# A four-layer graph network on one core: a new steady order of the tensor engine's groups, longer lags, and start and end written out in orders of their own

### What does this kernel compute?

```python
def reference(x, adj, nodemask, ...):
    x = _layernorm(x + _L0_gnn_ref(x, adj, L0_gnn_W))        # "m": mean over neighbours, linear, relu
    x = _layernorm(x + _L1_gnn_ref(x, adj, Wq, Wk, Wv))      # "a": adj * exp(q k^T), normalised, times v
    x = _layernorm(x + _L2_gnn_ref(x, mask, adj, adj, ...))  # "h": 8 heads of 64, softmax + adj + exp(-adj)
    x = _layernorm(x + _L3_gnn_ref(x, adj, Wv, aw, Wk, bk))  # "k": transition matrix T, relu(sum_k T^k x Wk)
    return x
```

### Which lines change?

On every engine the common body is replaced by one function for each operation (`do_...(n)`, for the n-th pair), a list of calls for the start, a loop with an order of its own, and a list of calls for the end. In the loop, as in the start and the end, a wait names the operation that is waited for (a semaphore's count, or a marked instruction of `EDGE`), in place of `claim`. PSUM banks are assigned anew. The lags grow: on PE the layers m, a, h and k stood at 0, 1 to 2, 2 to 3 and 4, and stand at 0 to 1, 2 to 3, 3 to 5 and 6 (pairs are counted from 1 in the calls, so that do_mW0(t + 1) has lag 0). In the loop before, PE's fp32 groups were aXT; kXT S1 S0; aS; x2T; ksj T11 T10; T00 T01; PV1 PV0 kT, each set off by fp32r products; after, they are x2T T10; aS T01 kXT; T11 S0 S1 T00 ksj PV1 PV0; kT aXT. The start runs mW0 to the seventh pair and the layers a and h several pairs along before the loop begins at t = 7. The low parts of Wqkv, Wy01 and Wy2's main columns are made on POOL in place of DVE.

```diff
-    "tensor": {0: """mW0 mW1 mA0 mA1""",
-        1: """aXT aG aS aV""",
-        2: """aPV1 aPV0 x2T k0""",
-        3: """k1 q0 q1 S1 S0 v1 v0 T11 T10 T00 T01 PV1 PV0 out1 out0""",
-        4: """kXT y20 y21 ksj y011 y010 kT Ty0 Ty1 TT0 TT1"""},
...
-LAG = {op: lag for table in LAGS.values() for lag, ops in table.items() for op in ops.split()}
-DEPTH = {engine: max(table) for engine, table in LAGS.items()}
...
+BANK = {
+    "m0": 3, "m1": 4, "aXT": 5, "aG": 0, "aV": 5, "aS": 1, "aPV0": 2, "aPV1": 1, "x2T": 1, "k0": 7, "k1": 0, "q0": 3,
+    "q1": 5, "v0": 1, "v1": 6, "Se0": 5, "So0": 7, "Se1": 3, "So1": 4, "T00": 0, "T01": 6, "T10": 6, "T11": 6, "PV0": 0,
+    "PV1": 6, "out": 3, "kXT": 2, "y20": 1, "y21": 2, "y010": 2, "y011": 7, "ksj": 1, "kT": 6,
 }
...
+EDGE = {
+    ("mW1", 1): 1, ("mW1", 2): 2, ("aG", 1): 3, ("mA0", 2): 4, ("mW1", 3): 5, ("aPV0", 1): 6, ("aG", 2): 7, ("mW1", 4): 8,
+    ("k1", 1): 9, ("aPV0", 2): 10, ("v0", 1): 11, ("aG", 3): 12, ("mA0", 5): 13, ("T01", 1): 14, ("aG", 4): 15,
...
-        def program(engine, name, step, setup=None):
-
-            prologue = DEPTH[name] + 1
-            for t in range(prologue):
-                step(t)
-                if t == 0 and setup:
-                    setup()
-            with engine.Fori(prologue, pairs) as t:
-                step(t)
-            for t in range(pairs, pairs + DEPTH[name]):
-                step(t)
...
+            with sp.Fori(9, pairs) as t:
+                do_Lx0T(t); do_LadjT0(t); do_Lmask(t - 4); do_LadjT1(t - 3); do_Lx0(t - 1); do_Ladj2(t - 3); do_Ladj3(t - 6)
+                do_Sy(t - 8)
...
+            def low(pair, src, index, after):
+                pool.wait_ge(S["weights_hi"], WEIGHT[after])
+                return pool.tensor_tensor(pair[1][index], src, as_f32(pair[0][index]), ALU.subtract)
+
+            def loQ():
+                for c in range(C):
+                    last = low(Wqkv, wqkv_in[:, c, 0], (every, c, 0), "hiQ")
+                last.then_inc(S["weights_pool"], 1)
...
+            with pool.Fori(8, pairs) as t:
+                do_x2b(t - 4); do_aRs(t - 3); do_hRs(t - 5); do_x1b(t - 2); do_mR(t - 1); do_mXlo(t + 1); do_mAlo(t + 1)
+                do_gM(t - 3); do_aP(t - 2); do_mix(t - 3); do_exs(t - 2); do_aPlo(t - 2); do_kRs(t - 6)
...
+            def mark(instruction, edge):
+                if edge:
+                    instruction.then_inc(S["edge_pe"], 1)
...
-                if on("q0"):
-                    claim("q0")
-                    heads_qk("q0", 0, 0).then_inc(S["q0"], 1)
...
+            def do_mW0(n):
+                mean_weights(0).then_inc(S["mW0"], 1)
+
+            def do_mA0(n, edge=False):
+                pe.wait_ge(S["mL0"], n)
+                mark(product3(bank_of("m0")[:, 0:D + 2], part(adjm, every, 0), part(my, every, 0), skip=True), edge)
+
+            def do_mW1(n, edge=False):
+                pe.wait_ge(S["mXlo"], n)
+                mark(mean_weights(1), edge)
+
...
+            def do_k0(n):
+                pe.wait_ge(S["hXlo"], n)
+                heads_qk("k0", 1, 0).then_inc(S["k0"], 1)
+
+            def do_k1(n, edge=False):
+                mark(heads_qk("k1", 1, 1), edge)
+
+            def do_q0(n):
+                heads_qk("q0", 0, 0).then_inc(S["q0"], 1)
...
+            pe.wait_ge(S["weights_lo"], WEIGHT["loM"]); pe.wait_ge(S["mXlo"], 1); do_mW0(1)
+            pe.wait_ge(S["weights_lo"], WEIGHT["loM"]); do_mW1(1, edge=True); pA(); pe.wait_ge(S["mAlo"], 1); do_mA0(1)
+            pe.wait_ge(S["mL1"], 1); do_mA1(1); pCol(); pRow(); pe.wait_ge(S["mH1"], 1); pe.wait_ge(S["mXlo"], 2); do_mW0(2)
+            pe.wait_ge(S["ident"], 3); pe.wait_ge(S["edge_dve"], EDGE["mN", 1]); do_aXT(1); do_mW1(2, edge=True)
+            pe.wait_ge(S["weights_lo"], WEIGHT["loP"]); do_aG(1, edge=True); pe.wait_ge(S["mL1"], 2); pe.wait_ge(S["mAlo"], 2)
+            do_mA1(2); do_mA0(2, edge=True); pe.wait_ge(S["weights_lo"], WEIGHT["loV"]); pe.wait_ge(S["aXf"], 1); do_aV(1)
+            pe.wait_ge(S["aGT"], 1); do_aS(1); pe.wait_ge(S["mH1"], 2); pe.wait_ge(S["mXlo"], 3); do_mW0(3); do_mW1(3, edge=True)
+            pe.wait_ge(S["aVlo"], 1); pe.wait_ge(S["aPlo"], 1); do_aPV1(1); do_aPV0(1, edge=True)
+            pe.wait_ge(S["edge_dve"], EDGE["mN", 2]); do_aXT(2); do_mA0(3); pe.wait_ge(S["mL1"], 3); do_mA1(3)
+            do_aG(2, edge=True); pe.wait_ge(S["aXf"], 2); do_aV(2); pe.wait_ge(S["mH1"], 3); pe.wait_ge(S["mXlo"], 4); do_mW0(4)
+            do_x2T(1); do_mW1(4, edge=True); pe.wait_ge(S["hXlo"], 1); do_aS(2); pe.wait_ge(S["weights_pool"], WEIGHT["loK"])
+            do_k0(1); pe.wait_ge(S["mAlo"], 4); do_mA0(4); pe.wait_ge(S["weights_pool"], WEIGHT["loK"]); do_k1(1, edge=True)
+            pe.wait_ge(S["mL1"], 4); do_mA1(4); pe.wait_ge(S["weights_pool"], WEIGHT["loQ"]); do_q1(1); pe.wait_ge(S["aPlo"], 2)
...
+            with pe.Fori(7, pairs) as t:
+                pe.wait_ge(S["ev1"], t - 4); do_T10(t - 4); pe.wait_ge(S["aXf"], t - 2); do_aV(t - 2); do_mA0(t); do_mA1(t)
+                do_k0(t - 3); pe.wait_ge(S["aGT"], t - 2); do_k1(t - 3); do_aS(t - 2); pe.wait_ge(S["eT10"], t - 4); do_T01(t - 4)
+                do_kXT(t - 5); pe.wait_ge(S["aVlo"], t - 2); do_q1(t - 3); pe.wait_ge(S["mH1"], t); do_q0(t - 3)
+                pe.wait_ge(S["aEx"], t - 2); do_y20(t - 5); do_y21(t - 5); pe.wait_ge(S["eT01"], t - 4); do_T11(t - 4)
+                do_S0(t - 3); do_S1(t - 3); do_T00(t - 4); do_ksj(t - 5); do_PV1(t - 4); do_PV0(t - 4)
+                pe.wait_ge(S["kylo1"], t - 5); do_aPV0(t - 2); pe.wait_ge(S["x01"], t - 3); do_y011(t - 5)
+                pe.wait_ge(S["kz"], t - 5); do_aPV1(t - 2); pe.wait_ge(S["x11"], t - 3); do_mW1(t + 1); do_out1(t - 4)
+                do_out0(t - 4); do_kT(t - 5); do_aXT(t - 1); pe.wait_ge(S["aH1"], t - 2); do_y010(t - 5); do_v0(t - 3)
+                do_Ty1(t - 5); do_Ty0(t - 5); do_v1(t - 3); do_mW0(t + 1); do_aG(t - 1); do_TT1(t - 5); do_TT0(t - 5)
+                pe.wait_ge(S["ev0"], t - 3); do_x2T(t - 2)
...
+            do_kT(30); do_out0(31); do_Ty1(30); do_Ty0(30); do_v1(32); do_TT1(30); do_TT0(30); do_v0(32, edge=True); do_T00(32)
+            pe.wait_ge(S["ev1"], 32); do_T10(32); do_kXT(31); pe.wait_ge(S["eT10"], 32)
+            pe.wait_ge(S["edge_dve"], EDGE["M01", 32]); do_T01(32, edge=True); pe.wait_ge(S["kXlo"], 31); do_y21(31); do_y20(31)
+            pe.wait_ge(S["eT01"], 32); do_T11(32); do_PV0(32); do_PV1(32); do_ksj(31); do_y011(31); do_out1(32); do_out0(32)
+            do_kT(31); do_y010(31); do_Ty1(31); do_Ty0(31); do_TT1(31); do_TT0(31); do_kXT(32); do_y20(32); do_y21(32); do_ksj(32)
+            do_y011(32); do_kT(32); do_y010(32); do_Ty1(32); do_Ty0(32); do_TT1(32); do_TT0(32)
...
+            with act.Fori(8, pairs) as t:
+                do_kNm(t - 6); do_E10(t - 4); do_kThi(t - 6); do_aXhi(t - 2); do_mE1(t); do_E00(t - 4); do_k1hi1(t - 6)
+                do_k1hi0(t - 6); do_ev0(t - 4); do_ev1(t - 4); do_mE0(t); do_aXf(t - 2); do_hXhi(t - 3); do_mXhi(t + 1)
+                do_aGT(t - 2); do_E11(t - 4); do_aVhi(t - 2); do_mAhi(t + 1); do_aE(t - 2); do_eT10(t - 4); do_kXhi(t - 5)
+                do_ek0(t - 3); do_ek1(t - 3); do_aEx(t - 2); do_eq1(t - 3); do_eT01(t - 4); do_eq0(t - 3); do_kyhi0(t - 5)
+                do_kyhi1(t - 5); do_ex(t - 2); do_eT11(t - 4); do_aPhi(t - 2); do_eT00(t - 4); do_kz(t - 5); do_ohi1(t - 4)
+                do_ohi0(t - 4); do_E01(t - 3); do_yN(t - 6)
...
+            with dve.Fori(7, pairs) as t:
+                do_mN(t - 1); do_hN(t - 5); do_aVlo(t - 2); do_mH1(t); do_M00(t - 4); do_kXlo(t - 5); do_M11(t - 4); do_mH2(t)
+                do_kylo0(t - 5); do_ks(t - 5); do_kylo1(t - 5); do_x01(t - 3); do_x11(t - 3); do_x00(t - 3); do_x10(t - 3)
+                do_kE(t - 5); do_olo1(t - 4); do_olo0(t - 4); do_kW(t - 5); do_aH1(t - 2); do_M01(t - 3); do_hH1(t - 4)
+                do_kTlo(t - 5); do_aH2(t - 2); do_aXlo(t - 1); do_M10(t - 3); do_k1lo1(t - 5); do_k1lo0(t - 5); do_aN(t - 2)
+                do_hH2(t - 4); do_mL1(t + 1); do_aR(t - 1); do_mL0(t + 1); do_kH1(t - 5); do_hXlo(t - 2); do_kH2(t - 5)
```

More of the change, by code:

```diff
@@ L86 @@
[L86 to L89, removed]
@@ L96, in build @@
+LOADS = {"m": 1, "p": 3, "q": 2, "a": 2, "h": 3, "k": 2 * HOPS}
+def build(nc, x, xt, adj, adjt, mask, maskT, wm, wq, wk, wvT, bv, columns, wqkv, wout, bout, wkvT, kab, wk3, bk3_rows, out):
     pairs = x.shape[0] // G
-    def active(op, t):
-        return not isinstance(t, int) or 0 <= t - LAG[op] < pairs
     with ExitStack() as ctx:
@@ L248, in setup, with dWk @@
                 load_row("in_h", bout_bc[:], bout.unsqueeze(0))
+            def dWk():
                 for k in range(HOPS):
                     load_weight("in_k", wk3_in[:, k], wk3[k])
[L251 to L303, removed]
-                    gate()
-                    sp.dma_start(x0[:], xg[pair("Lx0")]).then_inc(S["Lx0"], 16)
@@ new lines, in low, with loK @@
+            def low(pair, src, index, after):
```

(183 more changed lines are left out.)

1524 lines of the change are left out of this document (726 added, 798 removed), and 19 rows, old and new, of tables (CLAIMED, EDGE, PRODUCTS).

### Where does the old version spend its time?

The page is one execution under the profiler, slowest core; times in us unless marked ns, Lnnn a source line. Parts: engine busy times, 40 slices in busy tenths (PEclk is TensorE's granted clock), DMA queues, the critical chain, the costliest instruction groups (busy, mean ns, idle before and its releaser), DMA issues.

```text
span 1140.5 us, 27652 instructions
## 1 busy us (share of the span) xinstructions
PE 1080.0 (95%) x8816; PEld 992.6 (87%) x8816; DVE 939.6 (82%) x3795; ACT 755.8 (66%) x2381; POOL 445.8 (39%) x746
## 2 busy tenths in 40 slices
PE   4497999999999999999999999999999999999994
PEld 4487999999999999999999999999999999999883
DVE  2667888888888888888888888888888888888763
ACT  2364777766667766666777766677766666777662
POOL 1453334443443444344333444433434344333211
PEclk8698999999999999999999999999999999999997
DMA  6111011111111111111111111111111111100000
GB/s 221 56 40 40 30 39 47 37 42 43 47 33 41 40 38 42 42 47 38 38 38 46 35 42 46 44 32 39 46 38 41 43 47 38 29 24 21 15 15 18
DMA packets 53674, 48.46 MB, mean 42 GB/s; under 512 B 13328, under 2 KB 49040, under 8 KB 53648
## 3 DMA queue, kind: packets, MB, share of 16 engines
q1 hardware_dynamic: 53648, 48.14, 14.2%
HBM read 39.73 MB, written 8.39 MB: 42 GB/s over the span
## 4 chain that ended last, share of the span: by engine, by line
PE 90%; DVE 5%; ACT 2%; issue 1%; DMA 0%; POOL 0%; SPq 0%; ACTq 0%; DVEq 0%; POOLq 0%
PE bank L416 23%; PE bank L418 22%; PE bank L417 22%; PE bank L519 5%; PE bank L535 5%; PE bank L526 5%; PE bank L487 4%; PE bank L637 2%; PE bank L655 1%; PE bank L687 1%; DMA work<-in_L_gnn_W 0%; DVE stats_k L1178 0%; DVE ksum L1159 0%; DVE msum L1053 0%; DVE h_k L1174 0%
## 5 line engine op out<-in xcount | busy, mean ns | idle before, releaser
L715 ACT ACTIVATE work<-bank 128x512 f32<-128x512 f32 x256 | 144.5, 622 | 9.5 <-PE bank L526 8.2
L416 PE MATMUL bank<-xT_h_hi,Wqkv_hi 128*128 128x256 f32 x512 | 149.8, 293 | 0.0
L418 PE MATMUL bank<-xT_h_hi,Wqkv_lo 128*128 128x256 f32 x512 | 144.1, 281 | 0.0
L417 PE MATMUL bank<-xT_h_lo,Wqkv_hi 128*128 128x256 f32 x512 | 143.9, 281 | 0.0
L388 POOL TENSOR_TENSOR ap<-ae,adj1T 128x256 f32<-128x256 f32 x32 | 23.6, 736 | 227.5 <-ACT ae L842 227.5
L782 ACT ACTIVATE work<-bank 128x512 f32<-128x512 f32 x32 | 19.2, 601 | 124.5 <-PE bank L418 124.5
L416 PE MATMUL bank<-Wy_hi,xT_k_hi 128*128 128x258 f32 (+1 forms) x256 | 94.5, 369 | 3.7 <-DVE xT_k_lo L988 1.5
L416 PEld LDWEIGHTS bank<-xT_h_hi,Wqkv_hi 128*128 128x128 f32 x512 | 96.6, 189 | 0.4 <-DVE xT_h_lo L1104 0.2
L417 PEld LDWEIGHTS bank<-xT_h_lo,Wqkv_hi 128*128 128x128 f32 x512 | 96.6, 189 | 0.0
L418 PEld LDWEIGHTS bank<-xT_h_hi,Wqkv_lo 128*128 128x128 f32 x512 | 96.5, 188 | 0.0
L418 PE MATMUL bank<-Wy_hi,xT_k_lo 128*128 128x258 f32 (+1 forms) x256 | 88.4, 345 | 0.0
(11 more groups left out here) (213 smaller groups left out, 4034.3 us busy)
## 6 DMA issues: line engine op xcount, KB each, us to landing
x0T<-in_x_T SPq DMA_DIRECT2D x32, 256.0 KB, 2.6
x<-in_x SPq DMA_DIRECT2D x32, 256.0 KB, 2.7
adj<-in_adj_rows SPq DMA_DIRECT2D x64, 128.0 KB, 2.0
out<-y SPq DMA_DIRECT2D x32, 256.0 KB, 2.2
adj0T<-in_adj_T SPq DMA_DIRECT2D x32, 128.0 KB, 2.2
adj1T<-in_adj_T SPq DMA_DIRECT2D x32, 128.0 KB, 2.0
work<-in_L_gnn_W_qkv SPq DMA_DIRECT2D x1, 1536.0 KB, 9.9
mrow<-in_nodemask SPq DMA_DIRECT2D x32, 32.0 KB, 2.4
```

Source lines behind the costliest of these rows:

```text
L416: pe.matmul(o, lhs[0], rhs[0], start=first, stop=False, skip_group_check=skip)
L417: pe.matmul(o, lhs[0], rhs[1], start=False, stop=False, skip_group_check=skip)
L418: return pe.matmul(o, lhs[1], rhs[0], start=False, stop=last, skip_group_check=skip)
L715: return act.activation(dst, src, ACT.Copy)
```

### How long did it take before?

| | |
|---|---|
| profiled execution, time | 1142.3 us |
| its span | 1140.5 us |
| PE busy | 1080.0 us (95%), 8816 matmuls |
| DVE busy | 939.6 us (82%) |
| ACT busy | 755.8 us (66%) |
| POOL busy | 445.8 us (39%) |
| share of PE in the chain that ended last | 90% |

### What was predicted before the run?

The tensor engine (PE) was taken to bound the kernel. Gains of 7 (loop) + 14 (start idle) + 2 (clock) + 3 (end) = 26 us, less some 3 us for new waits, gave 1119 us, range 1102 to 1137.

### Did it help?

Faster: a run takes 2.4% less time than it did.

The kernel after took 1115.09 us (median of 4 runs, 1112.09 to 1116.01) beside 1142.15 us for the kernel before: a ratio of 0.9756, 95% interval 0.9732 to 0.9781, 27 us less. Its profiled execution took 1115.77 us, with a span of 1113.7 us.

What follows compares the result with a forecast made beforehand.

Steps and rivals of the forecast that it cites:

- a net gain of 4: In the loop: about 7 us saved by fewer fp32/fp32r alternations, less some 3 us for new waits.
- The tensor engine bounds the loop, and the ends are where it idles: Middle: PE busy 939.43 of 940 us; idle 38.3 us in the first 100 us, 22.1 in the last 101.
- The start gives 14 us of idle time and 2 us through the clock: First 100 us: later pairs' mean layer fills holes, idle from 38 to about 24 us; 2 us from less low-clock time.
- the first 11 us: Start of the kernel, where weights arrive: the new start was said to be unable to fill this time.
- The end gives 3 us: Last 101 us: the last pair's hop layer still runs alone, so of 22 us idle perhaps 3 go.
- Three alternations between fp32 and fp32r groups fewer save 7 us in the loop: PE's loop: seven alternations a pair become four, each return to fp32r costing some 0.09 us; about 7 us over 25 iterations.
- New waits in the loop cost 3 us: Loop: some 3 us lost to new waits, with DVE already 88% busy (822.67 of 940 us).
- The feared case: Loop: new DVE orders make PE wait about 1 us each pair, cancelling the gain, some 1149 us; slower had chance 0.07.

### Why was the prediction right on the whole, and wrong in the loop?

The main cause of the result is the start. In the first 100 us PE issued 602 matmuls in place of 388, which at the loop's 0.1202 us each is worth 25.7 of the 27 us; its idle time there fell from 38.3 to 14.0 us. The hand-made order accounts for most: with the start and its later loads put back into the loop's own order, and all else as in the kernel after, the kernel took 1133.28 us, 18.2 us more.

The forecast was 1119 us, of 26 us of gains less 3 for new waits; the time was 1115.09. That the two are so close is in part luck: the start gave some 10 us more than was forecast, and the loop lost some 5 us where a net gain of 4 was forecast. Its steps:

- **The tensor engine bounds the loop, and the ends are where it idles.** Right. The start's long waits of 8.0 and 7.5 us, behind single chains of the first pair, are gone. One of them was DVE doing 5.1 us of weight splits ahead of the split that PE waited for.
- **The start gives 14 us of idle time and 2 us through the clock.** Right in kind, too small: idle time fell by 24.3 us, to 14.0 and not to about 24. More of the first pairs' chains was filled with other pairs' work than was supposed, and the first 11 us, held to be out of reach, gave 3.3 us: the wait for the first weights fell from 10.9 to 7.6 us, the largest part of what stayed. Idle time is a rough measure, since it hangs on the clock: a run with the weights' low parts back on DVE issued 601 matmuls in its first 100 us at a clock of 1.00, and PE was idle for 18.5 us. The granted clock over those 100 us rose from 0.83 to 0.95, that is, less of them was spent at the lower of the two levels; the clock's part wasn't measured by itself.
- **The end gives 3 us.** Right: PE's idle time in the last 100 us of the span fell from 21.6 to 19.7 us, and by the count of matmuls the end is worth some 3.4 us.
- **Three alternations between fp32 and fp32r groups fewer save 7 us in the loop.** This step failed. Each was priced at the 0.09 us that the first fp32r matmul after transposes takes longer. But four transposes pay that 0.09 us at their end in either order: x2T, the transposes of the heads' input, took 0.44 us to the next start with more transposes (T10) behind it, and 0.35 us with an fp32r group (aV) behind it, whose first matmul then took 0.21 in place of 0.12. In a loop in which PE waits for nothing, parting T10 from x2T left the period at 32.91 to 32.92 us, beside 32.90. That loop's 32.90 us is only 0.06 us under the 32.96 of the kernel before, 1.5 us over 25 iterations and not 7; and not even these come from the fp32 groups, which with the extra time of the fp32r matmuls beside them take 8.86 us a pair in the kernel before and 8.85 in that loop.
- **New waits in the loop cost 3 us.** Right in kind, too small: the loop's period rose from 32.96 to 33.15 us in the mean, some 5 us in all, where the forecast had a net gain of 4. The feared case, in which DVE's orders make PE wait 1 us in each pair, occurred at 0.28 us a pair. (The 1149 us named for it hold this 1 us some 30 times; over the loop's 25 iterations it would have been about 1144.)

The cause of the loop's loss is shown. From TT0, PE's last product of an iteration, a chain of DVE operations leads to y20, the last layer's first product in the next iteration, and from there PE runs on to TT0: a circle. One of the chain's operations is h_k, the last layer's residual sum, done twice a pair. The new orders put GpSimd's xT_m_lo, the split of the first layer's input (step mXlo), 0.05 us ahead of the first h_k, and the two took 967 ns in the mean in place of 405: the first 1525, the second 410. Of these 1.12 us a pair PE lost 0.28 us at y20. With xT_m_lo moved to the end of GpSimd's list, and nothing else changed, h_k took 419 ns, PE's hole was gone, the period fell to 32.90 us and the kernel to 1109.21 us, 5.9 us below the kernel after. A rival explanation is that DVE mixes the heads (M00) ahead of the split that y20 needs. With these two exchanged the hole at y20 vanished, but M00 ran into another GpSimd operation, took 1.62 us in place of 1.14, PE waited at the next transposes (T11), and the kernel took 1120.53 us. That run alone doesn't settle it; the move of xT_m_lo does, since the hole went with M00 still ahead of the split.

The Trainium skill bears on this in SBUF — State Buffer, section "Who interferes with whom": a DVE instruction with two SBUF inputs contends with a GpSimd instruction that reads SBUF, and "Issue order, not op shape, decides who blocks." The trace agrees, both ways: the first h_k, begun 0.05 us after xT_m_lo, took 1.53 us in place of some 0.41, and GpSimd's mix, begun 0.17 us after DVE's h_m, took 1.18 us in place of 0.73.

Left open: of the idle time of the start that went without the new order, some 9 us, 3.0 are the shorter wait for the first weights; the rest is shared by longer lags and the new places of weights and loads, and no run parts them. Making the low parts of the weights on DVE again cost 4.7 us, though the first 100 us held as many matmuls (601 beside 602). Of the 2.8 us between the profiled executions 1.7 lie in a slightly longer period and 1.0 in an end at a lower granted clock (0.88 beside 0.92 in the last 100 us), which the edit doesn't touch; the rest stays open.

### What carries over to other kernels?

Where the bounding engine is full in the loop and idle in the start, an order of the start's own is the larger prize: here 18 us of 27, while regrouping the loop's own work gave 1.5 us at best. Price a change of kind between two groups by the start-to-start time of the whole group in both neighbourhoods, since a cost seen at the next group's first instruction can stand within the group itself in another order. When the order on several engines changes, compare the mean durations of unchanged operations on DVE and GpSimd: one that grew without a new shape points to a collision. Moving its partner to where DVE has no such operation was the cure here; another exchange on DVE only made a new collision, and collisions off the circle cost the period nothing.
